# Cross attention: VectorE copies a block of sequence 2's turned tokens in the step of its turn

## The diff under test

VectorE's loop took both kinds of its pieces from `pieces(n - 1)`, a step behind TensorE. Now the `"x"` pieces come from `pieces(n)`: block `k` is copied in step `k` instead of step `k + 1`, in the same place of the step, after the step's reduction `greatest(n)` and the reciprocal `invert(n - 1)`. The `"w"` pieces stay a step behind. TensorE, ScalarE, GpSimd and the transfers are as before, and the number of instructions is the same.

```diff
                 for use in pieces(n - 1):
                     if use[0] == "w":
                         low_output(use[1])
-                    elif use[0] == "x":
+                for use in pieces(n):
+                    if use[0] == "x":
                         take_tokens(*use[1:])
```

## The program it belongs to

```python
x = x + self_attention(layernorm(x))                 # x: (16, 512, 512), 16 heads of 32
q, k, v = (feature_map(y) for y in (layernorm(x), ctx, ctx))   # ctx: (16, 120, 512)
#   feature_map: z = y @ fm_w.T + fm_b per head; concat(exp(z), exp(-z)), 64 wide
scores = einsum('nqhd,nkhd->nhqk', q, k) / sqrt(512)
out = einsum('nhql,nlhd->nqhd', softmax(scores), v)
x = x + out.reshape(n, 512, 1024) @ fc_w.T + fc_b    # the cross attention
x = x + expert_ffn(layernorm(x))
```

## The kernel as it stood

| what | value |
|---|---|
| median of the runs | 458.72 us |
| the profiled execution's own time | 458.61 us |
| its span, slowest of 8 cores (core 2) | 456.7 us |
| spans of the 8 cores | 452.4 to 456.7 us |
| TensorE busy | 422.2 us, 92% |
| VectorE busy | 293.1 us, 64% |
| ScalarE busy | 294.1 us, 64% |
| GpSimd busy | 99.8 us, 22% |
| 32 reductions of the scores (L1131), mean | 649 ns |
| 4 copies of turned tokens (L1169), median | 658 ns |

### Profiler output for the unedited kernel

One profiled execution on the slowest core, in us unless ns is written; L12 is line 12 of the kernel. 1 busy time (PEld: TensorE's weight loads), 2 busy tenths in 40 slices (PEclk: granted clock), 3 DMA queues, 4 the chain that ended last, 5 costly groups with the idle time before them and its releaser, 6 DMA issues. The chain is left out here.

```text
span 456.7 us, 9633 instructions; the slowest of 8 cores (452.4 to 456.7 us)
## 1 busy us (share of the span) xinstructions
PE 422.2 (92%) x3406; PEld 306.4 (67%) x3406; DVE 293.1 (64%) x633; ACT 294.1 (64%) x817; POOL 99.8 (22%) x123
## 2 busy tenths in 40 slices
PE   7789999989998999999989799999999979999875
PEld 5668886765766585769544567877777655799642
DVE  4675578767876788888876654666675465301595
ACT  2326458868886887798975686666656335534573
POOL 2340200003010301011012444343545133000036
PEclk9799999989999999999999899999999999999999
DMA  8957901868087717486000800400000039723406
GB/s 219 252 132 184 211 20 23 187 184 184 7 187 201 162 24 163 145 186 206 2 0 25 306 22 2 154 31 1 2 2 0 1 103 335 238 85 93 142 4 185
DMA packets 34078, 52.67 MB, mean 115 GB/s; under 512 B 5247, under 2 KB 13567, under 8 KB 34031
## 3 DMA queue, kind: packets, MB, share of 16 engines
q1 hardware_dynamic: 34031, 52.06, 42.2%
HBM read 33.17 MB, written 2.10 MB: 77 GB/s over the span
## 5 line engine op out<-in xcount | busy, mean ns | idle before, releaser
L672 ACT ACTIVATE sa_prob<-sa_prob,sa_top 128x512 f32<-128x512 f32 x128 | 92.2, 721 | 44.2 <-DVE sa_top L563 42.9
L563 DVE CUSTOM_DVE_ANT_0 sa_prob<-sa_ps_s,sa_bias 128x512 f32<-128x512 f32 x128 | 85.8, 686 | 23.5 <-PE sa_ps_s L366 13.0
L376 PEld LDWEIGHTS sa_ps_t<-shared_ident,sa_prob 128*128 128x128 f32 x512 | 61.6, 143 | 37.2 <-ACT sa_prob L672 18.0
L376 PE MATMUL sa_ps_t<-shared_ident,sa_prob 128*128 128x128 f32 x512 | 79.6, 280 | 2.2 <-ACT shared_y L499 2.1
L366 PE MATMUL sa_ps_s<-sa_stack 128*128 128x512 f32 x128 | 61.6, 484 | 3.9 <-DVE sa_top L563 3.3
L1038 PE MATMUL ca_ps_f<-cross_fc_split,ca_oT 128*128 128x512 f32 x192 | 53.2, 413 | 1.2 <-DVE tokens L1165 1.2
L499 DVE COPY shared_y<-sa_ps_t 128x512 f32<-128x512 f32 x62 | 42.7, 689 | 17.9 <-PE sa_ps_t L376 17.6
L1228 ACT ACTIVATE ca_prob<-ca_ps_s,ca_ntop 128x120 f32<-128x120 f32 x128 | 44.5, 365 | 4.8 <-DVE ca_ntop L1137 4.5
L298 POOL TENSOR_TENSOR tokens<-tokens,sa_o 128x512 f32<-128x512 f32 x8 | 10.2, 1277 | 169.1 <-DVEq L580 169.1
L928 POOL TENSOR_TENSOR ca_prob<-ca_prob,ca_rtotal 128x480 f32<-128x480 f32 x32 | 31.8, 994 | 56.5 <-DVE ca_rtotal L1143 56.5
L336 PE MATMUL sa_ps_m<-early_xT_high,sa_w_parts 128*128 128x512 f32 x128 | 43.4, 406 | 0.2 <-DVE sa_xT_low L592 0.2
(11 more groups left out here) (166 smaller groups left out, 748.3 us busy)
## 6 DMA issues: line engine op xcount, KB each, us to landing
sa_stack<-sa_split SPq DMA_DIRECT2D x128, 128.0 KB, 2.4
shared_y<-in_f SPq DMA_DIRECT2D x32, 256.0 KB, 6.6
sa_bias<-in_skewed SPq DMA_DIRECT2D x16, 448.0 KB, 7.7
late_f<-in_f SPq DMA_DIRECT2D x24, 256.0 KB, 5.5
cross_fc<-in_fc SPq DMA_DIRECT2D x1, 2048.0 KB, 10.7
late_f_last<-in_f SPq DMA_DIRECT2D x8, 256.0 KB, 4.5
tokens<-in_x SPq DMA_DIRECT2D x4, 256.0 KB, 3.9
sa_raw<-in_wq SPq DMA_DIRECT2D x4, 256.0 KB, 5.3
```

The source lines that it names most:

```text
L376: tr = nc.tensor.transpose(ps_t[m % 3][:, t * P:(t + 1) * P], prob[:, h % PROBS, t, j * P:(j + 1) * P], ident[:])
L563: nc.vector.tensor_tensor_reduce(prob[:, hh % PROBS, t, :], ps_s[n % 3][:], bias[:, h % BIASES, off:off + L], -1.0, -LOWEST, ALU.add, ALU.min,
L672: nc.scalar.activation(tile, tile, ACT.Exp, bias=top[:, n % (2 * T):n % (2 * T) + 1], scale=-1.0, accum_out=total[:, cc, t, a:a + 1]).then ...
```

## Expected

The prediction took TensorE's start of the cross attention, a chain over two shared PSUM banks, to be the bound: 458.7 - 1.9 + 0.2 = 457.0 us. It named 456.9 us, 8 times in 10 between 455.5 and 458.2 us.

## Timing with the edit

The edit hardly moved the run time (-0.46%).

The changed kernel takes 456.77 us (median of 18 runs) against 458.57 us (median of 17 runs of the kernel before beside them). The ratio is 0.9954, with a 95% interval of 0.9935 to 0.9973: 2.1 us faster (0.0046 of 458.57), 1.2 to 3.0 us. Both medians still hold some executions in which the cores of a die ran at a lower clock; the ratio leaves them out.

The account below looks back on a forecast made before the run.

Parts of the forecast that it names:

- Where the gain is made, and that it lasts: Cross attention from about 270 us: TensorE has no gap, 6.00 us busy of 6.00, so reaching it sooner counts.
- The two shared banks and the second copy: Cross attention start: earlier copies let the first feature product start near 252.3 instead of 254.66 us, 2.3 us sooner.
- The negation that would not move: VectorE's 1.14 us negation beside GpSimd's bias addition stays, so ScalarE's third exponential still starts near 253.9 us.
- 1.9 us from the chain at the first product with the values: Through scores, exponentials and turns, that product moves from 264.62 to about 262.7 us, 1.9 us sooner.
- The slow stretch stays and takes back 0.2 us: The clock granted at 0.68 in 254 to 258 us stays slow and falls on more work, costing 0.2 us.
- The strongest way to no gain: VectorE waits for the fourth turn, delaying the next reduction and turned probabilities' copy about 2 us: 458.8 us; no chance given.
- The case of full clock: At the cross attention's start, denser work keeps the clock at full speed: about 456 us; no chance given.

## Afterwards

### Why the prediction was right, and where two of its steps were not

**The cause.** The change made the kernel 2.1 us faster (ratio 0.9954, interval 0.9935 to 0.9973) because VectorE's copy of the second turned block no longer stands behind the next step's reduction, a negation that GpSimd's work stretches to 1.14 us, and a reciprocal: in the kernel before these put 2.4 us between the first copy and the second, and TensorE's first feature product waited for the second. With that copy alone moved the ratio was 0.9955 (0.9938 to 0.9972); with the other three moved and this one left, 0.9992 (0.9972 to 1.0012). The gain has two parts, told apart by kernels in which TensorE's gaps were filled with idle transposes, so that the clock stayed up. At full clock on every core the start of the cross attention, from the first score matmul to the first output matmul, takes 19.17 us in the old order and 18.22 us in the new: 0.94 us is the order. Of this the second copy alone brings 0.74 us (18.43 us on all cores, at full clock), and the other three alone 0.06 us (19.11 us, on the one core that kept its clock). The rest, 2.18 less 0.94 = 1.2 us on average over the cores, is TensorE's clock. In the old order all 8 cores fell to half clock after the gaps of 1.00 and 1.83 us, which cost 1.5 us (20.70 against 19.17 us) and on two cores about 2.7 us; in the new order 3 of 8 did, at 1.6 us each (19.83 against 18.22 us). Filling the gaps of the old kernel, with nothing moved, gave a ratio of 0.9971 (0.9952 to 0.9989) by the clock alone.

**Where the gain is made, and that it lasts: right.** The prediction said that TensorE has no gap in the cross attention once the output matmuls run, so what counts is how early it gets there. There are small gaps later (43.64 of 44.00 us busy from 300 to 344 us before), but from the first output matmul to the last addition the stage took 100.15 us before and 100.11 us after.

**The two shared banks and the second copy: right.** The pieces go through two shared PSUM banks, and the prediction named VectorE's second copy as what the first feature product waits for. It forecast this product 2.3 us sooner, near 252.3 us on the core that it read, which is 4.5 us after the first score matmul. Measured: 4.50 us on the slowest core after, and 6.90 before, 2.4 us sooner. It also said that the third turn would no longer wait. That is so, but alone it is worth nothing: with the first, third and fourth copies moved the wait came back in the next gap (2.25 us).

**The negation that would not move: right.** ScalarE's third exponential needs a negation of 128x4 values on VectorE. It took 1.14 us beside GpSimd's bias addition in both kernels, against 0.17 us for the one a step earlier, and the third exponential starts 6.13 us after the first score matmul on core 2 before and on core 0 after. The Trainium skill ("GPSIMD Engine Reference", 1. Specifications) lists GpSimd's interfaces to SBUF as shared with VectorE, with contention against instructions in a mode of two ports or with two inputs from SBUF. The traces agree as far as they go: in the kernel before, the negation ended at 253.86 us and GpSimd's addition at 253.83. With only the second copy moved, the negation started 0.75 us into the addition, took 0.55 us and again ended 0.03 us after it. So its length is the wait for GpSimd's instruction to end. In which mode VectorE ran the negation no trace shows.

**1.9 us from the chain at the first product with the values: sized about right, but mostly not the order's.** The prediction said that the first product with the values would start 1.9 us sooner, and took all of it for the order. That start came 2.2 us sooner where the clock stayed up (14.66 against 16.86 us after the first score matmul). But the old start time held a stretch at half clock, and the forecast for the new one, 14.9 us after the first score matmul, is close to the cores at full clock (14.66) and far from those with a slow stretch (16.28). At equal clock the order brings 15.33 less 14.67 = 0.66 us at this point, and 0.94 us at the first output matmul.

**The slow stretch stays and takes back 0.2 us: the step that failed.** The prediction took the stretch at half clock to be the same in both orders, and a small loss after the change. It went away on 5 of 8 cores, and where it stayed it cost 1.6 us against the same kernel without it. Averaged over the cores that is 3/8 of 1.6 = 0.6 us, not 0.2. The clock was no loss of 0.2 us but a gain of 1.2 us on average. So the sum was right for a mixed reason: 2.5 us sooner without the stretch (20.70 to 18.22), less 0.6, plus 0.3 for the two cores that had a double stretch before (1.1 us each, averaged over eight), is 2.2 us, against a forecast of 1.9 less 0.2. That the two are so near is partly luck, since a start time that held the half clock made up for the gain that the prediction didn't give the clock. (Its sum came to 457.0 us; the 456.9 us that it named is 0.1 us lower, with no reason given.)

**The strongest way to no gain: did not happen.** The prediction said that there would be no gain if VectorE had to wait for the fourth turn of tokens, behind the scores and the first turned probabilities. On core 0 after, that turn was done at 253.29 us and VectorE was free for the copy at about 253.3 (it started at 253.33), with no wait shown. It was close: VectorE's own work in front just filled the time.

**The case of full clock: partly real.** The prediction gave about 456 us if the denser start kept the clock up. The changed kernel with its gaps filled kept it on all cores: ratio 0.9930, which is 455.4 us on the 458.57 of before. The Trainium skill ("TensorE: Matmul & The Clock Gate", Part 1) says that a monitor sets the clock from how busy the array has been lately, at 1.2 or 2.4 GHz. The traces agree: half clock after the two gaps with no filler, full clock with it, on all eight cores each.

Not settled: why three particular cores of the profiled execution after kept the slow stretch while five with the same instructions did not. All eight had the same gaps, about 0.65, 0.86 and 1.06 us, before the point where it began. The kernel with the second copy alone moved had none on any of its eight cores in its one profiled execution. Over its 6 executions, though, the mean span of its cores fell by 1.6 us and not by that trace's 2.6, so it is probably not free of them in general.

### What to carry to other kernels

Where pieces go in turn through two banks, find the one copy-out that the next product needs and issue it in the step in which its input is made; here the other three copies were worth nothing measurable without it. When you size a wait, compare both orders at the same clock: a gap costs its own length, and then the work behind it can run at half speed. Filling the gaps of the old kernel with idle matmuls on a free bank is a cheap way to learn which part of a gain is order and which is clock.

### What the runs showed of the hardware

- Two gaps of 1.00 and 1.83 us, with 0.66 us of transposes between them, brought TensorE to half clock on all eight cores. One gap of 2.25 us did so on seven of eight. The first two gaps, cut to at most 0.64 us by filler, didn't on any. In the new order gaps of 0.65, 0.86 and 1.06 us did on three of eight.
- Adding useless work made the kernel faster: 17 transposes in the old order gave a ratio of 0.9971 (0.9952 to 0.9989). With 15 in the new order it was 0.9930 against 0.9954 without them; these intervals overlap, so there it is not shown.
- At half clock 16 score matmuls (64x120) took 2.07 instead of 1.16 us, and two feature products (128x512) up to 2.04 instead of 1.02 to 1.10 us.
- A VectorE negation of 128x4 values took 1.14 us beside a GpSimd addition of 128x512, and 0.17 us alone. Started 0.75 us into the addition it took 0.55 us: in both cases it ended 0.03 us after the addition.
